# Normalisation inside the attention's job ring, early loads, per-pair scatter and run-wise semaphore clears in an eight-stage transformer kernel

**Profiler page.** How to read it: one execution, slowest core, us unless ns; L and a number is a source line. 1 busy time by engine, 2 the same in 40 slices (tenths; PEclk the granted TensorE clock), 3 DMA queues, 4 the chain that set the end, 5 groups by cost and what they waited for, 6 DMA issues and landing times. The chain is left out here.

```text
span 2763.9 us, 93665 instructions; the slowest of 8 cores (2746.1 to 2763.9 us)
## 1 busy us (share of the span) xinstructions
PE 2394.0 (87%) x38340; PEld 1717.6 (62%) x38340; DVE 1961.8 (71%) x3677; ACT 1732.7 (63%) x3233; POOL 1526.7 (55%) x1749
## 2 busy tenths in 40 slices
PE   6876999999999997889689999999999958857985
PEld 3434777777777774334267777777777734425653
DVE  5737888888888872688378888888888626733754
ACT  3656777777777773277567777777777634632641
POOL 2217887878787771000197878787877612220730
PEclk8988999999999997699889999999999968968987
DMA  3004233323232222100132323232322241010100
GB/s 98 2 4 129 71 83 85 86 82 86 82 86 81 64 71 61 47 2 2 70 86 63 94 73 96 71 91 76 92 76 71 64 105 30 2 64 27 74 32 8
DMA packets 102930, 178.71 MB, mean 65 GB/s; under 512 B 21388, under 2 KB 34079, under 8 KB 101288
## 3 DMA queue, kind: packets, MB, share of 16 engines
q1 hardware_dynamic: 102504, 172.71, 22.3%
HBM read 53.42 MB, written 0.52 MB: 20 GB/s over the span
## 5 line engine op out<-in xcount | busy, mean ns | idle before, releaser
L719 POOL TENSOR_TENSOR f_t<-f_t 128x512 f32<-128x512 f32 x384 | 500.3, 1303 | 150.0 <-DVE f_t L582 143.8
L1384 DVE TENSOR_REDUCE h_nm<-banks 128x1 f32<-128x512 f32 (+3 forms) x640 | 351.2, 603 | 96.2 <-PE banks L1112 51.2
L733 POOL TENSOR_TENSOR f_qn<-f_t,f_rn 128x512 f32<-128x512 f32 x384 | 401.6, 1046 | 16.3
L1314 ACT ACTIVATE h_e<-banks 128x1024 f32<-128x1024 f32 (+1 forms) x288 | 275.3, 978 | 140.4 <-PE banks L1129 140.1
L445 ACT ACTIVATE f_sq<-banks 128x512 f32<-128x512 f32 x384 | 226.9, 591 | 165.3 <-PE banks L285 163.7
L600 DVE TENSOR_REDUCE f_nm<-banks 128x8 f32<-128x512 f32 x192 | 132.8, 692 | 253.2 <-PE banks L322 251.9
L304 PE MATMUL banks<-c_ident,f_qn 128*128 128x128 f32 x1536 | 250.3, 286 | 38.9 <-ACT f_pt L475 21.4
L579 DVE TENSOR_TENSOR f_t<-banks,f_lt 128x512 f32<-128x512 f32 x384 | 261.7, 682 | 14.1 <-ACT f_sq L445 12.8
L582 DVE TENSOR_TENSOR f_t<-banks,f_lt 128x512 f32<-128x512 f32 x384 | 261.1, 680 | 0.0
L591 DVE TENSOR_REDUCE f_ns<-f_sq 128x8 f32<-128x512 f32 x384 | 251.6, 655 | 0.0
L349 PEld LDWEIGHTS banks<-f_pt,f_v 64*64 64x64 f32 x12288 | 197.6, 135 | 71.5 <-issue 71.5
(11 more groups left out here) (262 smaller groups left out, 5393.2 us busy)
## 6 DMA issues: line engine op xcount, KB each, us to landing
f_v<-f_vt SPq DMA_DIRECT2D x576, 128.0 KB, 2.4
f_v<-f_vt SPq DMA_DIRECT2D x384, 64.0 KB, 2.0
f_wraw<-in_f_wa SPq DMA_DIRECT2D x60, 256.0 KB, 3.1
s_sw<-s_raw SPq DMA_DIRECT2D x64, 128.0 KB, 2.0
f_w<-in_f_w SPq DMA_DIRECT2D x12, 533.0 KB, 4.5
f_wo<-in_f_wo SPq DMA_DIRECT2D x12, 512.0 KB, 5.5
h_qs<-h_parts SPq DMA_DIRECT2D x36, 128.0 KB, 2.5
h_ks<-h_parts SPq DMA_DIRECT2D x36, 128.0 KB, 2.4
```

What stands on the lines that cost most here:

```text
L719: nc.gpsimd.tensor_tensor(T3[:, n % 3, :], T1[:, n % 2, :], T2[:, n % 2, :], ALU.add).then_inc(S["t3_done"], 1)
L733: nc.gpsimd.tensor_tensor(QN[:, m % 2, :].rearrange("p (h d) -> p h d", d=DH), T3[:, m % 3, :].rearrange("p (h d) -> p h d", d=DH), RN[:, ...
L1314: nc.scalar.activation(E[:, n % EBUF, :, :, c0:FT], ps[:, :, :, c0:FT], ACT.Exp, scale=scale).then_inc(S["exp_done"], 1)
L1384: nc.vector.tensor_reduce(out=NM[:, u % RING, k, qt, 2 * a + j:2 * a + j + 1], in_=ps[:, 0:width(cq, qt, k)], axis=AX, op=ALU.max, negate= ...
```

**Old kernel.**

| | value |
|---|---|
| median of 3 runs | 2780.37 us |
| lowest, highest | 2765.36, 2883.43 us |
| time of the profiled execution | 2765.58 us |
| its span (slowest core, core 7) | 2763.9 us |
| spans of all cores | 2746.1 to 2763.9 us, clocks 0.927 to 0.937 |

**Computes.**

```python
x = L0_attn_a_x                                   # (2, 1024, 128) float32
x = x + L0_attn_a(layernorm(x))                   # 16 heads of 8, rotary, causal
x = x + L0_ffn(layernorm(x))                      # stack: 6 x (local attention, gated feed-forward)
x = x + L0_attn_b(layernorm(x))                   # latent attention, 16 heads, no mask
x = x + L0_ffn(layernorm(x))                      # the same stack again
x = x + L1_attn_a(layernorm(x))                   # plain causal attention, 16 heads of 8
x = x + L1_ffn(layernorm(x))                      # 8 experts, each takes its top 64 of 1024 tokens
x = x + L1_attn_b(layernorm(x))                   # attention in segments of 64, 16 heads of 64
x = x + L1_ffn(layernorm(x))

def L1_ffn(x):                                    # experts
    Sm = swapaxes(softmax(x @ Wg.T), 1, 2)
    G, I = top_k(Sm, 64)
    ex = take_along_axis(x[:, None], I[..., None], axis=2)
    h1 = gelu(ex @ W1 + b1)
    return zeros_like(x).at[batch, I].add(G[..., None] * (h1 @ W2 + b2))
```

**Patch.**

- `Signals.clear` clears each run of consecutive semaphore numbers with one instruction.
- Behind each of the three small-head attentions the next stage's normalisation is done chunk by chunk (four chunks of 256 tokens) as jobs "mean" and "var" of the attention's ring. The separate `layernorm` block at the opening of both feed-forward stacks and of the first expert stage is gone. The other three `layernorm` calls stay.
- The stack's first loads are issued at the end of the attention ahead of it, into tiles allocated for both stages. In the attentions, values are projected after the last queries and keys, and part of the rows is spread between the units.
- `spare` matmuls, whose output nothing reads, stand at the start of the stack, before the matmuls of its last two chunks, and in the wait for the experts' top-k.
- Experts: the gather has the one-hot as the stationary operand and tokens with gates (272 columns) moving, with transposes behind it; place matrices are made during the experts, and each pair is scattered as soon as it is done.

```diff
     def clear(self):
-        for s in self.sems.values():
-            self.nc.gpsimd.sem_clear(s)
+        numbers = sorted(s.num for s in self.sems.values())
+        first = numbers[0]
+        for n, after in zip(numbers, numbers[1:] + [None]):
+            if after != n + 1:
+                self.nc.gpsimd.sem_clear(range(first, n + 1))
+                first = after
...
+def stack_inputs(nc, ctx, C, wa_d, wo_d, cc_d):
+
+    def sb(name, shape, dt=F32):
+        return ctx.enter_context(nc.sbuf_tensor(C.named(name), shape, dt))
+
+    I = Inputs()
+    I.K = sb("f_k", [P, KBUF, HP, WIN + P])
+    I.RAW0 = I.K[:, :, :, :].rearrange("p b h t -> p (b h t)")[:, 0:3 * INNER]
+    I.WO = sb("f_wo", [P, 2, HP, DM])
+    I.CC = sb("f_cc", [P, 2, CC_COLS])
+    I.TAB = sb("f_tab", [P, TILES, 4 * DH])
+    I.masks = sb("f_masks", [P, 2, HP * KW], BF16)
+    I.S = S = Signals(nc, "tab_in w0_in wo_in cc0_in", "stack_in_")
+
+    def load(sp):
+        sp.dma_start(I.RAW0, wa_d[0, :, :]).then_inc(S["w0_in"], 16)
+        sp.dma_start(I.CC[:, 0, :], cc_d[0, :, :]).then_inc(S["cc0_in"], 16)
+        sp.dma_start(I.TAB[:, :, :], C.f_tab_d).then_inc(S["tab_in"], 16)
+        sp.dma_start(I.masks[:, :, :], C.f_mask_d).then_inc(S["tab_in"], 16)
+        sp.dma_start(I.WO[:, 0, :, :], wo_d[0, :, :].rearrange("p (h f) -> p h f", f=DM)).then_inc(S["wo_in"], 16)
+
+    I.load = load
+    return I
...
-        layernorm(nc, C, X, Z, first_loads, zeros)
...
                 def variance(j):
+                    if j >= 4 * DEPTH - 2:
+                        spare(nc, C, 0, 4)
...
                 def gates(j):
+                    if j >= 4 * DEPTH - 2:
+                        spare(nc, C, 0, 7)
...
+                spare(nc, C, 0, 10)
...
+def spare(nc, C, bank, times):
+
+    for _ in range(times):
+        nc.tensor.matmul(C.banks[:, bank, :], C.identb[:, :], C.spare[:, :], start=True, stop=True, skip_group_check=True)
...
+        def mean_step(cq):
+            return share_step(4 * cq + 3) + 7
+
+        def variance_step(cq):
+            return mean_step(cq) + 3
+
+        LAST = n_steps + LAG + 18
         for u, (cq, hg) in enumerate(units):
-            late = [(share_step(u), "share", (u,))] + ([(share_step(u) + 4, "out", (cq,))] if hg == 3 else [])
+            late = [(share_step(u), "share", (u,))]
+            if hg == 3:
+                late += [(share_step(u) + 4, "out", (cq,)), (mean_step(cq), "mean", (cq,)), (variance_step(cq), "var", (cq,))]
...
+                def spread_rows(u):
+                    which, c, at = made[u]
                     dst, parts = (KS, K_PARTS) if which else (QS, Q_PARTS)
                     for part, done in enumerate(("hi_done", "mid_done", "low_done")):
                         sp.wait_ge(S[done], u + 1)
                         for slot in range(SLOTS_QK):
                             if parts[slot] == part:
                                 sp.dma_start(dst[slot::KROWS, :, at], PARTS[:, which, part, at]).then_inc(S[f"made{u}_in"], 16)
+
+                sp.wait_ge(S0["rest_in"], 64)
+                first = 2 if causal else 3
+                for u in range(first):
+                    spread_rows(u)
                 for u, (cq, hg) in enumerate(units):
+                    if u >= 3 and first + u - 3 < n_made:
+                        spread_rows(first + u - 3)
                     sp.wait_ge(S["kept_done"], taken(place["turn", (u,)])[1])
                     if u:
                         sp.wait_ge(S["rows_in"], 32 * u)
...
                         row = 64 * a + SLOTS_QK
                         sp.dma_start(QS[row:row + 2, 2 * hg:2 * hg + 2, FT * cq:FT * cq + FT],
                                      NP[4 * a:4 * a + 4, u % RING, :]).then_inc(S["rows_in"], 16)
+                load_ahead(sp)
...
+                    elif what == "mean":
+                        cq, = args
+                        pe.wait_ge(S["job_done"], taken(place["out", (cq,)])[1])
+                        last = nc.tensor.matmul(ps[:, 0:FT], C.meanones[:, :], X[:, FT * cq:FT * cq + FT], start=True, stop=True)
+                    elif what == "var":
+                        cq, = args
+                        pe.wait_ge(S["sqn_done"], cq + 1)
+                        last = nc.tensor.matmul(ps[:, 0:FT], C.meanones[:, :], SQN[:, :], start=True, stop=True)
...
+                def square_rest(cq):
+                    act.wait_ge(S["job_done"], taken(place["mean", (cq,)])[1])
+                    if cq:
+                        act.wait_ge(S["kept_done"], taken(place["var", (cq - 1,)])[1])
+                    nc.scalar.activation(SQN[:, :], XCN[:, cq % 2, :], ACT.Square).then_inc(S["sqn_done"], 1)
+
+                def log_variance(i):
+                    cq, = jobs[i][2]
+                    act.wait_ge(S["job_ps"], i + 1)
+                    if cq >= 2:
+                        act.wait_ge(S["xn_done"], cq - 1)
+                    nc.scalar.activation(SDN[:, cq % 2, :], PB[:, JOB_BANKS[i % len(JOB_BANKS)], 0:FT], ACT.Ln,
+                                         bias=C.eps[:, 0:1]).then_inc(S["kept_done"], 1)
+
+                def inverse_deviation(cq):
+                    act.wait_ge(S["kept_done"], taken(place["var", (cq,)])[1])
+                    nc.scalar.activation(SDN[:, cq % 2, :], SDN[:, cq % 2, :], ACT.Exp, scale=-0.5).then_inc(S["rsn_done"], 1)
...
+                def normal_chunk(cq):
+                    dve.wait_ge(S["rsn_done"], cq + 1)
+                    dve.wait_ge(S["job_done"], taken(place["mean", (cq,)])[1])
+                    nc.vector.tensor_tensor(XN[:, FT * cq:FT * cq + FT], XCN[:, cq % 2, :], SDN[:, cq % 2, :], ALU.mult).then_inc(S["xn_done"], 1)
...
+        if not load_ahead:
+            layernorm(nc, C, X, XN)
...
+                pe.wait_ge(S["mr_done"], 7)
+                spare(nc, C, 7, 20)
...
-                    for kt in range(KT):
-                        n = KT * b + kt
-                        pe.wait_ge(S["oh_done"], n + 1)
-                        oh = OH[:, n % 4, :, :].rearrange("p e k -> p (e k)")
-                        nc.tensor.matmul(PB[:, b, :], XTL[:, kt, :], oh, start=(kt == 0), stop=False)
-                        nc.tensor.matmul(PB[:, b, :], XTH[:, kt, :], oh, start=False, stop=(kt == KT - 1))
-                        nc.tensor.matmul(PB[0:NE, 2 + b, :], SML[:, kt, :], oh, start=(kt == 0), stop=False)
-                        nc.tensor.matmul(PB[0:NE, 2 + b, :], SMH[:, kt, :], oh, start=False, stop=(kt == KT - 1)).then_inc(S["gat_ps"], 1)
-
-                pe.wait_ge(S["gm_done"], BATCH)
+                for kt in range(KT):
+                    pe.wait_ge(S["oh_done"], kt + 1)
+                    for pr in range(NP2):
+                        last = nc.tensor.matmul(PB[:, pr, 0:2 * ROW], OH[:, kt % 4, 2 * pr:2 * pr + 2, :].rearrange("p e k -> p (e k)"),
+                                                XS[:, kt, :, :].rearrange("p h f -> p (h f)"), start=(kt == 0), stop=(kt == KT - 1))
+                        if kt == KT - 1:
+                            last.then_inc(S["gat_ps"], 1)
+                    if kt < KT - 1:
+                        last.then_inc(S["gat_ps"], 1)
+
                 pe.wait_ge(S["cmt_done"], 2)
-                for b in range(BATCH):
-                    for e in range(NE):
-                        lo, col = 64 * (e % 2), NP2 * b + e // 2
-                        last = nc.tensor.matmul(PB[lo:lo + 64, 4, 256 + col:257 + col], GM[:, b, TOPK * e:TOPK * e + TOPK],
-                                                ONE[0:NE, 0:1], start=True, stop=True, skip_group_check=True)
-                last.then_inc(S["gc_ps"], 1)
-                pe.wait_ge(S["ex_done"], BATCH)
+                for pr in range(NP2):
+                    pe.wait_ge(S["xgb_done" if pr % 2 else "xga_done"], pr // 2 + 1)
+                    for half in range(2):
+                        last = nc.tensor.matmul(PB[:, (7, 4)[pr // 2], P * (pr % 2):P * (pr % 2) + P], XG[:, pr, half, 0:DM], C.ident[:, :], start=(half == 0),
+                                                stop=(half == 1), skip_group_check=True)
+                    if pr % 2:
+                        last.then_inc(S["ext_ps"], 1)
...
+                def scatter(pr):
+                    pe.wait_ge(S["os_done"], 2 * pr + 2)
+                    pe.wait_ge(S["oel_done"], pr + 1)
+                    for c in range(2):
+                        nc.tensor.matmul(PB[:, c, :], OEL[:, pr, :], OS[:, 2 * pr + c, :], start=(pr == 0), stop=False)
+                        nc.tensor.matmul(PB[:, c, :], OEH[:, pr, :], OS[:, 2 * pr + c, :], start=False,
+                                         stop=(pr == NP2 - 1)).then_inc(S["sc_ps"], 1)
+
                 for e in range(NE + 1):
                     if e < NE:
+                        places_wide(e)
                         up(e)
+                    if e >= 3 and e % 2 == 1:
+                        scatter((e - 3) // 2)
```

(73 more changed lines are left out.)

172 lines of the change are left out of this document (90 added, 82 removed).

**Predicted.** The prediction took TensorE as the limit inside the stacks and the waits of all engines at the seams as setting the end. It summed 19 + 8 + 19 + 8 + 12 - 5 = 61 us from about 2770: 2710 us, range 2680 to 2742.

**After the run.** New time over old: 0.9642, so faster.

The changed kernel takes 2674.39 us (median of 4 runs, 2671.96 to 2823.87). Beside the kernel before the ratio is 0.9642, with a 95% interval of 0.9579 to 0.9705. All ratios here leave out executions in which one die of the chip showed a lower granted clock than the other and took longer; that is why the medians of the kernel before, 2780.37 and 2831.9 us, lie above its undisturbed 2765 us.

A forecast was written before the change was run, and what follows sets the result against it.

The forecast's parts named there:

- Clears cost about 0.08 us for each semaphore: At stage ends: two stacks, two expert stages and the segment attention save about 19 us; the attentions' share is counted under openings.
- Openings of the stacks shorten by 9.5 us each: Start of each stack: early loads, one clear and normalisation in the attention's tail save 19 us for two; first expert stage 8.
- Normalising inside the attentions' ring costs 5 us in all: In each attention, 12 more activations and 12 more VectorE operations can stall the in-order ring; 5 us taken off the gain.
- Spare matmuls return 4 us in the tail of each stack: At each stack's end, if the clock holds, gates, gated, down and small matmuls return 4 us, 8 in all.
- The experts return 6 us per stage: In the expert stages, the overlap and the shorter gather should return 6 us per stage, 12 in all.
- Inside the two stacks nothing but a PSUM destination moves: Inside the stacks, about 2000 us, TensorE stays the limit; no gain was summed there.
- Nothing was summed for the openings of the attentions: At the start of the attentions, the prediction's sum has no term for the moved values, row spreads or experts' loads.
- The strongest way to the other side: In each attention, mean and variance jobs stop scores, some 15 us; spare matmuls delay real ones: 2765, at worst 2840 us.

**Why the prediction had the side right and the gain too small.**

The forecast was 2710 us, 2680 to 2742. It came out at 2674.4 us, 5.6 us below the range: faster, as forecast, but by 87 us in the mean of the cores where 61 were summed. The sum also started at 2770 us, where the profiled execution of the kernel before took 2765.6. Against the measured stretches, two steps that were given no price saved 35.9 us, one cost was 7.4 us larger than summed, and each other term came within 2 us, two of them by luck, as told below.

**The main cause of the gain** is that the stages' seams, where all engines wait for one serial chain, became shorter: the stretches from the end of one stage's work to the start of the next one's, openings included, fell by 65.6 of the 86.6 us. The largest single part is the clearing of semaphores: with one instruction for each semaphore again, and all else changed, the kernel took 2705.5 us instead of 2674.4 us, 30.5 us more in the mean span. Next come, each put back alone, the experts' weight loads moved out of the plain attention's opening (12.0 us), the deviation read from PSUM (10.5 us on four cores), the spare matmuls, whose output nothing reads (10.2 us), the order of values and rows in the attentions' opening (9.6 us) and the normalisation moved into the attentions' ring of TensorE jobs (5.1 us). These add up to 78 of the 87 us, each known to about 3 us. The rest was not isolated: the new gather and scatter of the experts and the early loads of the stacks were never put back. The traces show the two expert stages 13.3 us shorter, of which 2.1 came back without the spare matmuls, and the stacks' opening casts begin without waiting for loads.

Step by step:

- *Clears cost about 0.08 us for each semaphore; 19 us, and the attentions' share beside it.* Right in its mechanism and nearly in size. In the slowest core's timeline GpSimd waited 1.38 us instead of 4.87 behind the second stack. The step foresaw about 27 us in all (19, and by the same rate an estimated 2.8 behind each of three attentions); putting the single clears back cost 30.5.
- *Openings of the stacks shorten by 9.5 us each, that of the experts by 8.* Measured 9.1, 8.2 and 8.1. But most of what the normalisation gave there was paid elsewhere: with it put back into its own block the openings lost 14.4 us, the attentions gave back 11.8, and the kernel was only 5.1 us slower.
- *Normalising inside the attentions' ring costs 5 us in all, by stalls on the variance job.* Mis-sized: the attentions, from their first maxima to their last output, grew by 3.0, 5.5 and 4.0 us, 12.4 in all, and hardly a stall stands behind it (0.6 to 2.1 us of wait at the variance matmul in the latent attention). TensorE is the busiest engine there, and its added matmuls are paid in full: beside the kernel with the normalisation in its own block it was busy 4.6 us more in the latent attention, which took 5.2 us more. The step also counted 12 more VectorE operations in each attention; the diff has two for each of four chunks, 8.
- *Spare matmuls return 4 us in the tail of each stack.* The tails, from the first to the last residual addition, fell by 4.3 and 4.0 us, and their granted clock rose: before, it was 0.80 over the last 75 us of stack 2 (2174 to 2249 us), after, 0.99 over the same piece of work (a share of the full 2.4 GHz; the low level is 1.2 GHz). The mechanism is right, and the size in part luck: without the spare matmuls the tails took only 2.3 and 3.1 us more, and the last down matmuls 2.93 us instead of 1.56. With the deviation in SBUF again they took 2.3 us more in all, which the step did not foresee. The Trainium skill, "TensorE: Matmul & The Clock Gate", section "HAM oscillation — how this bites in real kernels", describes the same for work that is cut up by waits: the array drops to its low clock in them and starts each piece cold. By that rule, the trace agrees.
- *The experts return 6 us per stage.* Measured 6.5 and 6.9 us, but by luck. The step read 11.4 us of idle TensorE in a window of 50 us as the room that the overlap would fill. Only 1.8 us of it lay in the pair loop and the scatter; 9.6 lay behind them, in the meeting and the opening of the next stage. The pair loop and the scatter became 2.8 us shorter (29.6 to 26.8), the idle time in them 0.7, and the gather 2.8 us shorter (12.0 to 9.2). What of this the overlap gave was not isolated.
- *Inside the two stacks nothing but a PSUM destination moves.* This sentence named the change and priced it at nothing, and it is one of the two failed steps. (The two stacks take 1734 us with their tails, and not about 2000.) Each body, from the first projection to the first residual addition, became 6.7 and 6.2 us shorter, evenly over its layers. With the deviation in SBUF again they were 798.1 and 798.4 us (792.9 with it in PSUM). VectorE's product that reads it took 574 ns in the mean instead of 480, ScalarE's exponential that writes it 417 instead of 389, and GpSimd's additions 1304 instead of 1284. The Trainium skill, "Advanced Engine Details and Errata", section "GPSIMD Details", says that GpSimd shares a read and a write interface of SBUF with VectorE, and that VectorE instructions with two SBUF inputs conflict with it. By that rule the product has such a conflict only with the deviation in SBUF, and the trace agrees: its longest was 824 ns there and 481 ns with PSUM, with nearly the same median.
- *Nothing was summed for the openings of the attentions.* The other failed step, and the largest, 23.0 us: the latent opening, from the first normalisation matmul to the first maxima, fell from 45.4 to 33.2 us and the plain one from 34.1 to 23.3. The diff moved the value projections and the row spreads, and took the experts' loads out of the head of the plain attention; the prediction priced neither. With values and rows in their old order the latent opening was 44.2 us again, and the plain one did not grow. Of these 11.0 us, 5.7 are TensorE's clock: the twelve query matmuls took 10.6 us behind the values, at a granted clock of 0.50, and 4.9 us ahead of them, at 1.00. With the experts' loads first again the plain opening was 34.5 us, as six row transfers took 11.65 us to issue behind them instead of 3.82. The row transfers agree: behind the loads they took 5.0 us from issue to landing, and 2.4 without (medians). What made the issue itself longer is not shown.
- *The strongest way to the other side: the new mean and variance jobs stop the scores behind them, 15 us in each attention.* It did not come; the most was 5.5 us.

**What to carry to other kernels.**

In a kernel of many stages, cut both traces at the same instructions and sum the gaps: here the seams gave 65.6 of 86.6 us. A diff line that only changes where a small operand lives, or where in a queue a load is issued, deserves a row and a price of its own; the two that were passed over here were worth about 22 us. Work moved into a part where one engine is already busy nearly all the time (here TensorE, 86 to 88%) cost almost its whole length there, so the gain is only what the old place wasted. A window that reaches past the work it is meant to show lends its idle time to the wrong step.

**What the runs showed of the hardware.**

- A semaphore clear on GpSimd costs about 0.066 us, an estimate from two traces: 5.33 against 1.38 us of wait behind a stack with 60 of them (56 of the stack and 4 of its inputs).
- VectorE's product with both tensors in SBUF had nearly the same median as with one in PSUM (486 and 480 ns), but a mean of 574 against 480 ns, and GpSimd instructions beside it grew too. ScalarE's exponential of 256 columns took 417 ns to SBUF and 389 to PSUM. Moving the one operand to PSUM shortened a stretch of 798 us by 5.3 us.
- Six row transfers of 128 KB took 11.0 us (before) and 11.65 us to issue with a weight load of 2 MB ahead of them in the same queue, and 3.8 us without.
- Twelve float32 matmuls of 512 columns took 10.6 us behind 9.6 us of value matmuls of 128 columns (granted clock 0.50), and 4.9 us ahead of them (1.00). Set into the waits of a stack's tail, matmuls whose output nothing reads kept the clock at 0.99 where it was 0.80.
